# A graph kernel whose attention units take one exponent, and whose product with the counts spans two source columns

**Trace summary.** How to read it: one execution, slowest core, us unless ns; L and a number is a source line. 1 busy time by engine, 2 the same in 40 slices (tenths; PEclk the granted TensorE clock), 3 DMA queues, 4 the chain that set the end, 5 groups by cost and what they waited for, 6 DMA issues and landing times.

```text
span 5130.4 us, 98974 instructions
## 1 busy us (share of the span) xinstructions
PE 4113.1 (80%) x35970; PEld 3679.4 (72%) x35970; DVE 4056.6 (79%) x6336; ACT 2807.9 (55%) x3925; POOL 2165.9 (42%) x2116
## 2 busy tenths in 40 slices
PE   4588888888888888885782888888878378888884
PEld 3477777777777777774662888888866278888884
DVE  4477777777777777774892999999969489999997
ACT  2244444444444444443002999999920079999996
POOL 7777777777777777776003000111200300011111
PEclk7799999999999999996995999999989789999997
DMA  5577777777777777774561212222136312122221
GB/s 170 161 214 212 205 218 211 215 210 213 211 216 209 212 211 216 208 213 126 180 213 30 62 60 62 63 67 60 51 96 231 113 38 63 57 64 63 62 61 50
DMA packets 764457, 717.36 MB, mean 140 GB/s; under 512 B 97091, under 2 KB 632699, under 8 KB 764148
## 3 DMA queue, kind: packets, MB, share of 16 engines
q1 hardware_dynamic: 424818, 319.77, 20.9%
q10 hardware_dynamic: 271394, 258.61, 17.8%
q0 software_dynamic: 67936, 135.03, 9.3%
HBM read 536.76 MB, written 176.36 MB: 139 GB/s over the span
## 4 chain that ended last, share of the span: by engine, by line
POOL 31%; DVE 27%; issue 23%; PE 12%; ACT 5%; DMA 1%; ACTq 0%; SPq 0%; DVEq 0%; POOLq 0%
POOL ring_a L545 27%; DVE ring_b L1224 14%; DVE work L1213 6%; DVE work L1132 2%; PE ps L1425 2%; POOL node_tops L593 2%; ACT work L772 2%; PE ps L1549 2%; DVE work L1133 1%; ACT work L769 1%; PE ps L1388 1%; POOL ring_b L553 1%; PE ps L1398 1%; POOL P_compact L566 1%; PE ps L1478 1%
## 5 line engine op out<-in xcount | busy, mean ns | idle before, releaser
L545 POOL DMA_INDIRECT ring_a<-Q_table,late x1563 | 1653.2, 1058 | 477.2 <-issue 476.3
L1549 PE MATMUL ps<-tab_flat,ring_b 128*128 128x129 f32 x12152 | 1498.8, 281 | 67.9 <-DVE ring_b L1224 65.3
L1549 PEld LDWEIGHTS ps<-tab_flat,ring_b 128*128 128x128 f32 x12152 | 1434.4, 196 | 111.0 <-DVE ring_b L1224 108.8
L1213 DVE TENSOR_TENSOR work<-work 128x1024 f32<-128x1024 f32 (+1 forms) x784 | 930.9, 1187 | 44.4 <-ACT work L772 40.7
L769 ACT ACTIVATE work<-work,scores 128x1024 f32<-128x1024 f32 (+1 forms) x784 | 879.6, 1122 | 132.4 <-DVE ring_b L1224 109.0
L1224 DVE SCALAR_TENSOR_TENSOR ring_b<-work,ring_a 128x1024 f32<-128x1024 f32 (+1 forms) x784 | 928.7, 1185 | 3.6 <-PE ps L1549 3.3
L1425 PEld LDWEIGHTS ps<-work,tab_flat 128*128 128x128 bf16 x7936 | 796.1, 142 | 181.1 <-issue 175.1
L1021 DVE TENSOR_TENSOR_SCAN work<-ring_b,work,ps 128x512 f32<-128x512 bf16 x391 | 498.4, 1275 | 517.1 <-PE ps L1398 516.4
L1425 PE MATMUL ps<-work,tab_flat 128*128 128x49 bf16 x7936 | 874.9, 272 | 0.0
L772 ACT ACTIVATE work<-work,slope_src 128x1024 f32<-128x1024 f32 (+1 forms) x784 | 868.0, 1107 | 0.0
L600 POOL DMA_DIRECT2D run_rows<-ring_b x124 | 67.8, 547 | 1709.0 <-ACT ring_b L785 1709.0
(11 more groups left out here) (247 smaller groups left out, 4644.5 us busy)
## 6 DMA issues: line engine op xcount, KB each, us to landing
work<-P_compact SPq DMA_DIRECT2D x1563, 64.0 KB
work<-low_rows SPq DMA_DIRECT2D x312, 320.0 KB, 3.6
ring_b<-rank_rows ACTq DMA_DIRECT2D x194, 512.0 KB, 5.3
run_max<-tab_flat ACTq DMA_DIRECT2D x194, 512.0 KB
ring_a<-counts SPq DMA_DIRECT2D x98, 896.0 KB, 5.0
counts<-ring_a ACTq DMA_DIRECT2D x62, 784.0 KB, 3.9
ring_a<-Q_table,late POOLq DMA_INDIRECT x1563
ring_a<-counts SPq DMA_DIRECT2D x14, 672.0 KB, 4.3
```

The source lines that it names most:

```text
L545: pool.indirect_dma_start(out=q_ring[:, g % RING, j - j0, :], out_offset=None, in_=Q_table, in_offset=bass.IndirectOffsetOnAxis(ap=srcT_i[ ...
L1213: vector.tensor_tensor(e_ring[:, u % 3, 0:n], e_ring[:, u % 3, 0:n], f_ring[:, u % 2, 0:n], ALU.max).then_inc(weighed, 1)
L1549: m = tensor.matmul(sums_of(tau), lhsT=a_ring[:, u % RINGA, (tau - a) * P:(tau - a + 1) * P], rhs=tab[:, h, 0:F + 1], start=(h == 0 and (t ...
```

**Starting point.**

| what | value |
|---|---|
| median of 3 runs | 5126.56 us (5125.91 to 5129.02) |
| profiled execution, its own time | 5132.43 us |
| its span | 5130.4 us |
| TensorE matmul busy over the span | 4113.1 us (80%) |
| VectorE busy over the span | 4056.6 us (79%) |
| ScalarE busy over the span | 2807.9 us (55%) |
| GpSimd busy over the span | 2165.9 us (42%) |
| instructions | 98974 |
| maxima of `weigh`, L1213, both layers | 930.9 us busy, x784 |
| masks, L1224, both layers | 928.7 us busy, x784 |
| exponents, L769 and L772, both layers | 879.6 and 868.0 us busy, x784 each |
| TensorE sums, L1549, both layers | 1498.8 us busy, x12152 |

**Reference program.**

```python
def _gat_conv(x, W, att_src, att_dst, bias, src, dst, n_nodes):
    h = x @ W
    a_src = h @ att_src
    a_dst = h @ att_dst
    e = a_src[src] + a_dst[dst]
    e = jnp.where(e > 0, e, NEG_SLOPE * e)
    m = jax.ops.segment_max(e, dst, num_segments=n_nodes)
    ex = jnp.exp(e - m[dst])
    denom = jax.ops.segment_sum(ex, dst, num_segments=n_nodes)
    alpha = ex / denom[dst]
    msg = alpha[:, None] * h[src]
    return jax.ops.segment_sum(msg, dst, num_segments=n_nodes) + bias
```

**Patch.** A unit takes the maximum first and one exponent after it: VectorE computes max(x + 0.8 a_src, y), with the 0.8 a_src as a scalar for each partition, and ScalarE takes the exponent of that in place, with 0.2 a_src as its bias. Units are handled in pairs of source columns (four pairs in a load of 7 columns, the last of them a single column), and the product with the counts is one operation for a pair. The ring of weights holds two pairs, and the ring of masked weights two pairs in place of three units.

```diff
-    RINGC, RINGA = 3, 3
+    RINGC, RINGA = 3, 2
+    pairs = [(i * NB + q * HALF + c, min(2, HALF - c)) for i in range(NS) for q in range(LOADS) for c in range(0, HALF, 2)]
+    PAIRS = len(pairs)
+    pair_of = {u + c: g for g, (u, n) in enumerate(pairs) for c in range(n)}
...
-        e_ring = work[:, 4 * FD:7 * FD].rearrange("p (s e) -> p s e", s=3)
-        f_ring = work[:, 7 * FD:9 * FD].rearrange("p (s e) -> p s e", s=2)
-        a_ring = ring_b[:, 0:RINGA * FD].rearrange("p (s e) -> p s e", s=RINGA)
+        e_ring = work[:, 4 * FD:8 * FD].rearrange("p (s k c e) -> p s k c e", s=2, c=2, e=P)
+        a_ring = ring_b[:, 0:2 * RINGA * FD].rearrange("p (s k c e) -> p s k c e", s=RINGA, c=2, e=P)
...
                 def exponents(u):
                     i, h = divmod(u, NB)
                     n = (supers[i][1] - supers[i][0]) * P
-                    if h == 0:
-                        scalar.wait_ge(window_copied, 4 * (layer * NS + i + 1))
-                    if layer or u >= 3:
-                        scalar.wait_ge(masked, unit0 + max(u - 2, 0))
-                    scalar.activation(e_ring[:, u % 3, 0:n], x_rows[:, i % 2, 0:n], ACT.Exp, bias=scores[:, h, 0:1])
-                    if u >= 2:
-                        scalar.wait_ge(weighed, unit0 + u - 1)
-                    scalar.activation(f_ring[:, u % 2, 0:n], y_rows[:, i % 2, 0:n], ACT.Exp, bias=slope_src[:, h:h + 1]).then_inc(exped, 1)
+                    scalar.wait_ge(weighed, unit0 + u + 1)
+                    column = e_ring[:, pair_of[u] % 2, 0:n // P, u - pairs[pair_of[u]][0], :]
+                    scalar.activation(column, column, ACT.Exp, bias=slope_src[:, h:h + 1]).then_inc(exped, 1)
...
+                vector.tensor_scalar(steep_src[:, :], a_src, 1.0 - SLOPE, None, ALU.mult).then_inc(dve.up(), 1)
...
                 def weigh(u):
-                    i = u // NB
+                    i, h = divmod(u, NB)
                     n = (supers[i][1] - supers[i][0]) * P
-                    vector.wait_ge(exped, unit0 + u + 1)
-                    vector.tensor_tensor(e_ring[:, u % 3, 0:n], e_ring[:, u % 3, 0:n], f_ring[:, u % 2, 0:n], ALU.max).then_inc(weighed, 1)
-
-                def mask(u):
+                    if h == 0:
+                        vector.wait_ge(window_copied, 4 * (layer * NS + i + 1))
+                    g = pair_of[u]
+                    if layer or g >= 2:
+                        vector.wait_ge(masked, layer * PAIRS + max(g - 1, 0))
+                    vector.scalar_tensor_tensor(out=e_ring[:, g % 2, 0:n // P, u - pairs[g][0], :],
+                                                in0=x_rows[:, i % 2, 0:n].rearrange("p (k e) -> p k e", e=P), scalar=steep_src[:, h:h + 1],
+                                                in1=y_rows[:, i % 2, 0:n].rearrange("p (k e) -> p k e", e=P),
+                                                op0=ALU.add, op1=ALU.max).then_inc(weighed, 1)
+
+                def mask(g):
+                    u, two_of = pairs[g]
...
-                    vector.wait_ge(weighed, unit0 + u + 1)
-                    if layer or u >= RINGA:
-                        vector.wait_ge(unit_summed, unit0 + max(u - RINGA + 1, 0))
-                    vector.scalar_tensor_tensor(out=a_ring[:, u % RINGA, 0:n].rearrange("p (k e) -> p k e", e=P),
-                                                in0=e_ring[:, u % 3, 0:n].rearrange("p (k e) -> p k e", e=P), scalar=CAP,
-                                                in1=count_ring[:, q % RINGC, 0:k, c * P:(c + 1) * P],
-                                                op0=ALU.min, op1=ALU.mult).then_inc(masked, 1)
+                    vector.wait_ge(exped, unit0 + u + two_of)
+                    if layer or g >= RINGA:
+                        before = sum(pairs[g - RINGA]) if g >= RINGA else 0
+                        vector.wait_ge(unit_summed, unit0 + before)
+                    vector.scalar_tensor_tensor(
+                        out=a_ring[:, g % RINGA, 0:k, 0:two_of, :].rearrange("p k c e -> p k (c e)"),
+                        in0=e_ring[:, g % 2, 0:k, 0:two_of, :].rearrange("p k c e -> p k (c e)"), scalar=CAP,
+                        in1=count_ring[:, q % RINGC, 0:k, c * P:(c + two_of) * P],
+                        op0=ALU.min, op1=ALU.mult).then_inc(masked, 1)
...
-                weigh(0)
-                for u in range(UNITS):
-                    i, h = divmod(u, NB)
-                    if u + 1 < UNITS:
-                        weigh(u + 1)
-                    mask(u)
+                for u in range(sum(pairs[0])):
+                    weigh(u)
+                for g, (first, two_of) in enumerate(pairs):
+                    if g + 1 < PAIRS:
+                        for c in range(pairs[g + 1][1]):
+                            weigh(pairs[g + 1][0] + c)
+                    mask(g)
+                    for u in range(first, first + two_of):
+                        i, h = divmod(u, NB)
...
-                    tensor.wait_ge(masked, unit0 + u + 1)
+                    tensor.wait_ge(masked, layer * PAIRS + pair_of[u] + 1)
```

More of the change, by code:

```diff
@@ L111, in edge_network @@
     RINGX, RINGL = 4, 3
-    RINGC, RINGA = 3, 3
+    RINGC, RINGA = 3, 2
+    pairs = [(i * NB + q * HALF + c, min(2, HALF - c)) for i in range(NS) for q in range(LOADS) for c in range(0, HALF, 2)]
+    PAIRS = len(pairs)
+    PAIRS_OF_LOAD = -(-HALF // 2)
+    pair_of = {u + c: g for g, (u, n) in enumerate(pairs) for c in range(n)}
     CAP = 1.0e30
@@ L206, in edge_network @@
         windows = sb("windows", [P, NT, 2])
-        slope_src = sb("slope_src", [P, NB])
+        slope_src, steep_src = sb("slope_src", [P, NB]), sb("steep_src", [P, NB])
         src_high_b, src_low_b = sb("src_high_b", [P, NB], BF16), sb("src_low_b", [P, NB], BF16)
@@ L244, in edge_network @@
         x_rows, y_rows = (work[:, a * FD:(a + 2) * FD].rearrange("p (s e) -> p s e", s=2) for a in (0, 2))
-        e_ring = work[:, 4 * FD:7 * FD].rearrange("p (s e) -> p s e", s=3)
-        f_ring = work[:, 7 * FD:9 * FD].rearrange("p (s e) -> p s e", s=2)
-        a_ring = ring_b[:, 0:RINGA * FD].rearrange("p (s e) -> p s e", s=RINGA)
-        at = RINGA * FD
+        e_ring = work[:, 4 * FD:8 * FD].rearrange("p (s k c e) -> p s k c e", s=2, c=2, e=P)
+        a_ring = ring_b[:, 0:2 * RINGA * FD].rearrange("p (s k c e) -> p s k c e", s=RINGA, c=2, e=P)
+        at = 2 * RINGA * FD
         sums_sb, runs_sb = (ring_b[:, at + a * W:at + (a + 2) * W].rearrange("p (s f) -> p s f", s=2) for a in (0, 2))
@@ L451, in load_low @@
                     if layer and g == 0:
-                        sync.wait_ge(masked, UNITS)
+                        sync.wait_ge(masked, PAIRS)
                         sync.wait_ge(unit_summed, UNITS)
@@ L468, in load_counts @@
                     if q >= RINGC:
-                        sync.wait_ge(masked, layer * UNITS + (q - RINGC + 1) * HALF)
+                        sync.wait_ge(masked, layer * PAIRS + (q - RINGC + 1) * PAIRS_OF_LOAD)
                     sync.dma_start(count_ring[:, q % RINGC, 0:e - a, :],
@@ L758, in copy_round @@
                     if k == 2 and i >= 2:
-                        scalar.wait_ge(exped, unit0 + (i - 1) * NB)
+                        scalar.wait_ge(weighed, unit0 + (i - 1) * NB)
                     scalar.activation((x_rows, y_rows)[which][:, i % 2, a * P:e * P], ps[6][:, 0:(e - a) * P], ACT.Copy).then_inc(window_copied, 1)
@@ L1218, in mask @@
                     k = supers[i][1] - supers[i][0]
-                    n = k * P
                     vector.wait_ge(counts_landed[q % RINGC], counts_value[layer * NS * LOADS + q])
-                    vector.wait_ge(weighed, unit0 + u + 1)
-                    if layer or u >= RINGA:
-                        vector.wait_ge(unit_summed, unit0 + max(u - RINGA + 1, 0))
-                    vector.scalar_tensor_tensor(out=a_ring[:, u % RINGA, 0:n].rearrange("p (k e) -> p k e", e=P),
-                                                in0=e_ring[:, u % 3, 0:n].rearrange("p (k e) -> p k e", e=P), scalar=CAP,
-                                                in1=count_ring[:, q % RINGC, 0:k, c * P:(c + 1) * P],
-                                                op0=ALU.min, op1=ALU.mult).then_inc(masked, 1)
+                    vector.wait_ge(exped, unit0 + u + two_of)
[7 more added lines that the diff above has]
+                        op0=ALU.min, op1=ALU.mult).then_inc(masked, 1)
                 def same_target(tau):
@@ L1244, in vector_program @@
                     window_hots(0, k)
-                weigh(0)
-                for u in range(UNITS):
-                    i, h = divmod(u, NB)
-                    if u + 1 < UNITS:
-                        weigh(u + 1)
-                    mask(u)
[L1251 to L1254, removed]
+                for u in range(sum(pairs[0])):
[7 more added lines that the diff above has]
+                        i, h = divmod(u, NB)
```

(6 more changed lines are left out.)

**After the run.** Run time went up by 0.73%.

The changed kernel takes 5164.62 us (median of 8 runs, 5158.91 to 5168.98) beside 5127.79 us for the kernel before (8 runs, 5120.76 to 5130.88). The ratio is 1.0073, with a 95% interval of 1.0062 to 1.0084: 37 us slower, where the sum of the forecast gave 68.

The account below looks back on a forecast made before the run. The prediction took VectorE to bound the attention loops. Its terms, 51 + 37 + 4 - 24, gave 68 us more, for a forecast of 5193 us, with a range of 5135 to 5230.

Parts of the forecast that it names:

- VectorE as the pace: In the two attention loops VectorE sets the pace, busy for 248.97 of 250 us, against TensorE's 221.09 and ScalarE's 232.09.
- The scalar for each partition in the maximum: In the loops' maxima on VectorE, a scalar for each partition costs 0.065 us in each of 784, 51 us.
- the case made for a faster kernel: In the loops, scalar price and drain hide behind long operations, only merged masks count: about 5103 us; chance of faster 0.14.
- The wait of a pair's first maximum for the mask just ahead of it: With only two pair slots on VectorE, this wait costs 0.12 us in about 310 of 448 pairs, 37 us.
- The merged masks: On VectorE a load of 7 columns has 4 masks in place of 7, 336 fewer in all, saving about 24 us.
- The start of each layer: The exponent, now behind the first maximum, adds about 2 us at each layer's start, 4 us in the sum.
- So the halved work of ScalarE is worth nothing by itself: In the attention loops VectorE sets the pace, so halving ScalarE's work gains no time and the sum is VectorE's.
- Few new waits on TensorE: TensorE gets more room in each pair and two pair slots hold four units, so few new waits; no size given.

**Why the prediction was right in its direction and too high in its sum.**

The main cause of the outcome: VectorE sets the pace of the attention loops, the change put about 85 us of new cost on it and took 22 us off by merging masks, and it also freed VectorE of about 36 us of waits in the old loops, 28 of them for ScalarE's exponents and in gaps that the profile doesn't show as idle. New waits of the masks for TensorE's sums took about 15 us. The two unit loops went from 1851.9 to 1893.1 us, and the kernel from 5127.79 to 5164.62.

- VectorE as the pace: right. It was busy for 249 of 250 us before and 247.5 after, and the new costs and the saving came at their prices on VectorE.
- The scalar for each partition in the maximum, forecast at 51 us, was right and a little too high: with a plain number in its place (a term of the computation left out) the loops were 45 us shorter. It costs 0.06 us on each of 784 maxima, in operations of 1.2 us. So it is not hidden behind a long operation, and the case made for a faster kernel, that this price and the wait for an own result would both be hidden, falls with it and with the next point.
- The wait of a pair's first maximum for the mask just ahead of it, forecast at 37 us, was right: with a third pair slot, so that nothing waits for its neighbour, the loops were 40 us shorter and the time was that of the kernel before (ratio 0.9999, 0.9990 to 1.0009).
- The merged masks, forecast to save 24 us: with the product taken column by column again the loops were 22 us longer. Right.
- The start of each layer, forecast to cost 4 us because the exponent now comes behind the first maximum: wrong, and in its sign. The old first maximum waited for two exponents, until 3.53 and 2.25 us after the last copy of the rows in the two layers; the new one starts 0.03 us after it, and the first mask doesn't wait. That is 5.7 us saved ahead of the loops and 1.9 in them.
- "So the halved work of ScalarE is worth nothing by itself": wrong, and this is the step that failed. It was read from VectorE's 248.97 busy us in 250. But durations overlap by 0.08 us there, as the prediction itself used, so gaps of 0.06 us leave the busy share full and the idle column empty. The old exponents of a unit could begin only when the mask three units back was done, and about half of the maxima started 1.20 us after the mask ahead of them and not 1.14. With a fourth slot for the exponents alone all of these starts came to 1.135 us, but slower gathers on GpSimd made that kernel 70 us slower than before. With the stores of the run rows moved off GpSimd's queue as well, the old kernel's maxima and masks followed each other without gaps, in 1815.5 us of loops and 5085.83 us in all, ratio 0.993 (the stores' move was not timed by itself). The change has this gain too, because with one exponent in place of two no maximum waits for ScalarE: with the third pair slot a maximum started 1.135 us after a one-column mask on average. That is the largest part of the difference between the 68 us forecast and the 37 measured.
- "Few new waits on TensorE": nearly right, but not nothing. Masks stood idle for 13.1 us waiting for TensorE's sums where it had been 3.3, and by the starts this costs 15 us, as each of the 34 waits also loses the overlap of 0.08 us.

The account closes. From the 1815.5 us without gaps: 45 for the scalar, 40 for the own wait and 15 of waits for TensorE, less 22 for the merged masks and 2 at the starts of the loops, give 1891.5 us; 1893.1 were measured. That is 41 us over the old loops; less the 5.7 saved ahead of them it is 35.5, beside 36.8 in the times. (The forecast time was 5193 us, where 68 us on top of the 5126.56 of before give 5195.)

The second half of the change, the pairs, seems to be needed for a reason that the prediction did not name. With one exponent and single columns the kernel took 5331.03 us, 206 us more than before: the exponent and the run's copy behind it then come after the maximum of the same step, TensorE waits for that copy and VectorE for TensorE (120 us in the loops, in place of 26), and masks waited 77 us for TensorE's sums, in place of 3. In the changed kernel, where the maxima run two columns ahead, VectorE's wait behind that copy is 28.8 us. That the longer lead is the reason is argued from the traces; no run had it alone.

On the wait for an own result, the Trainium skill (VectorE: DVE Perf Modes, "The DRAIN you can't avoid") says that the next operation starts when the pipeline has emptied, but earlier if it is not held, and that in a row of eight copies a semaphore after each cost nothing extra. The trace agrees that it can start earlier: operations that wait for nothing start 0.08 us before the one ahead has ended. The second does not carry over to this loop, where every maximum and mask signals a semaphore and what costs is the wait for the one just ahead: a maximum that has it starts 0.03 us behind the end of the mask, 0.12 us later than without it, in 304 places, and the loops were 40 us shorter without it.

**What to carry to other kernels.**

On a saturated engine, compare the distance between starts with the best distance in the same trace; the busy share and the idle column can't show gaps shorter than the overlap of two operations, 0.08 us here. When an operation is moved or merged, look at which result of the same engine it now waits for: one more slot, so that it is the result before the last, was worth the whole 37 us here. And when a saturated engine loses its last gaps, see who lived in them before counting the gain.

**What the runs showed of the hardware that was not expected.**

GpSimd's gathers by index were slower where VectorE's operations with two inputs in SBUF (on-chip memory) had fewer gaps: on average over a kernel 1.37 us each in the kernel before, 1.50 in the changed one, 1.66 in it without the scalar, 2.11 with three pair slots, 4.72 with four exponent slots and 8.51 with four slots and the stores moved, where maxima and masks have no gaps left. The gathers that came after the loops took 1.0 us in every one of these kernels. The plain stores of GpSimd beside them took 0.55 us in each kernel that had them. With the stores behind the gathers, in one program, the kernel with four exponent slots was 70 us slower than before, where without them it was 38 us faster. The Trainium skill (SBUF — State Buffer, "Who interferes with whom") says that a VectorE instruction with two SBUF inputs contends with a GpSimd instruction that reads SBUF, and not with one that only writes it. The gathers, which read their indices from SBUF, agree with it; that the port is the cause no run here isolates.
